# Writing the products of the last 24 maxima before the scores twice into their bank

## The chip, the cores and the metric

The program runs on all 8 cores of one Trainium2 chip, each with its own quarter of one sequence; nothing is exchanged between cores. The metric is the device time in microseconds of the slowest core. Each core has TensorE (PE, with its weight loads shown apart as PEld), VectorE (DVE), ScalarE (ACT), GpSimd (POOL) and the DMA queues; SP issues most transfers. The trace records the clock that TensorE was granted: 1.00 stands for 2.4 GHz and 0.50 for 1.2 GHz.

## The reference

One causal attention layer over 2 sequences of 2048 rows of width 256 with 16 heads, then a mixture of experts, a gated layer, and the mixture again, each on a normalised input and added to x. Cut to what matters here:

```python
def reference(...):
    x = batch                                              # (2, 2048, 256)
    n = layernorm(x)
    q, k, v = split(n @ (sigma_qkv / s(W_qkv, u_qkv) * W_qkv))   # s: spectral norm by one step
    att = softmax(where(causal, q @ k.T * 16 ** -0.5, -big))     # 16 heads of 16
    x = x + (att @ v) @ (sigma_proj / s(W_proj, u_proj) * W_proj)
    x = x + moe(layernorm(x))        # 8 experts, top 2, and a shared one of 512
    x = x + gated(layernorm(x))
    x = x + moe(layernorm(x))
```

## The kernel before

Each core takes 512 queries (every fourth row of one sequence) against the 2048 keys of that sequence. Engines are programmed one by one, each with its instructions in a fixed order, and they meet at semaphores; nothing reorders them. TensorE's program has four stages: the projections of queries, keys and values; a stretch in which the first maxima are taken (the prologue); 64 attention steps (4 groups of 4 heads, 16 steps each); and 40 rounds of expert work.

The softmax needs a maximum for each query. For each group of heads, TensorE multiplies queries and keys tile by tile: an item is one product of 97 rows by 128 queries by 512 keys, written as 128x512 into one of three banks in turn (`ring`, `RING = 3`), and VectorE then reduces it to one column of maxima (`take_max`: line 1294 where the tile meets the causal border, line 1297 elsewhere). An item's matmul waits until VectorE has reduced the item three places before it (`s_mx`). A group has 40 items and a "turn": once all 40 are reduced, VectorE takes the maxima over tiles (`mneg`, line 1279), TensorE transposes them into a bank (line 957), ScalarE copies them out (`mneg_t`, line 762) and sends them by DMA as one more row under the queries (`qp<-mneg_t`, semaphore `s_m`). Only then can the scores of that group begin (line 989, or 986 for the narrow steps at a group's end). The items of group g+1 are spread over the steps of group g (`SLOTS`), so the prologue holds group 0's 40 items, the first 8 items of group 1, and group 0's turn: 49 entries of the list `STREAM`, numbered from 0.

Entries 0 to 19 (`MAX0 = 20`) stand between the last projections. From entry 20 on this loop sets TensorE's order:

```python
last_values = {taken: 0, taken + 4: 1}
for i in range(taken, PROLOGUE):
    if i in last_values:
        project_values(KCH - 1, last_values[i])
    max_and_norm(i)
```

So the last two value projections (12 matmuls each, lines 872 to 874) stand ahead of entries 20 and 24. `max_and_norm` writes the item and, after entries 22 to 29, one of 8 back products that belong to the spectral norms (line 937): matrices of 128x128 times one column, two such products after entries 22 to 27 and four after entries 28 and 29 (the chip runs each as two instructions, so the trace shows 4 and 8). After entry 32 comes a small product that sums them (`sigmas`, line 944), which waits for VectorE's squares behind the maximum of entry 30. Entries 33 to 42 follow, then the turn (entry 43), then entries 44 to 48, then the first scores.

Of the kernel before, what the change touches and what calls it, by code (L numbers as in the profile page):

```python
# [6 lines left out]
P = 128  # L7
# [6 lines left out]
CH = 512  # L14
# [19 lines left out]
HPG = 4  # L34
# [4 lines left out]
MROW = PROW + 1  # L39
# [26 lines left out]
RING = 3  # L66
# [3 lines left out]
PROLOGUE = NBANK + 1 + AHEAD  # L70

EARLY = {2: (0, 2), 3: (4, 4), 4: (5, 5)}
MAX0 = sum(map(sum, EARLY.values()))


NBACK = 3 * KC + KC
SIG0 = MAX0 - sum(EARLY[NSEQ - 1]) + 1
SIG_BACK = {SIG0 + 11 + i: i for i in range(NBACK)}
# [49 lines left out]
def query_place(h):  # L128

    return h % 2 * (HPG // 2) + h // 2  # L130
# [6 lines left out]
def maxes_before(i):  # L137
    return sum(b != "turn" for _, b in STREAM[:i])
# [39 lines left out]
def build(nc, xk_in, xq_in, krow_in, live_in, wqkv_in, uqkv_in, sqkv_in, wproj_in, uproj_in, sproj_in,  # L178
# [11 lines left out]
    with ctx:  # L190
        def sb(name, shape, dt=f32, stack=ctx):
            return stack.enter_context(nc.sbuf_tensor(name, shape, dt))

        def sem(name):
            return ctx.enter_context(nc.semaphore(name))
# [74 lines left out]
        kp = sb("kp", [P, NPAIR, N], f32r, keys)  # L270
# [15 lines left out]
        qp = [sb(f"qp{i}", [P, HPG, QN], f32r, quer) for i in range(RING)]  # L286
# [86 lines left out]
        s_s1, s_mx, s_pm, s_mt, s_mts = (sem(n) for n in ("s_s1", "s_mx", "s_pm", "s_mt", "s_mts"))  # L373
# [495 lines left out]
        def _(pe):  # L869
# [76 lines left out]
            def max_item(i):  # L946
                g, b = STREAM[i]
                psum = ring[i % RING]
                if i >= RING:

                    if STREAM[i - RING][1] == "turn":
                        pe.wait_ge(s_mts, STREAM[i - RING][0] + 1)
                    else:
                        pe.wait_ge(s_mx, maxes_before(i - RING) + 1)
                if b == "turn":
                    pe.wait_ge(s_pm, g + 1)
                    pe.transpose(psum[0:HPG * QT, 0:P], mneg[:, :], ident[:, :]).then_inc(s_mt, 1)
                    return
                s, c, h = BANKS[b]
                if b == 0:  # L960
                    pe.wait_ge(s_ql[g], 2 * len(Q_PARTS) * 16)
                if g == 0:
                    pe.wait_ge(s_kl[c], 2 * len(K_PARTS) * 16)
                elif b == 0:
                    pe.wait_ge(s_kg[g], len(K_PARTS) * 16)
                pe.matmul(psum[:, :], qp[g % RING][0:MROW, query_place(h), s * P:(s + 1) * P],  # L966
                          kp[0:MROW, (HPG * g + h) // 2, c * CH:(c + 1) * CH], start=True, stop=True).then_inc(s_s1, 1)

            def scores(k, r):
                g, j = divmod(k, KT)  # L970
# [60 lines left out]
            def max_and_norm(i):  # L1031
                max_item(i)
                if i in SIG_BACK:
                    back_product(SIG_BACK[i])
                if i in SIG_PE:
                    sig_steps[SIG_PE[i]]()
# [26 lines left out]
            for k in range(NSTEP + LAG):  # L1063
                items = SLOTS[k] if k < NSTEP else []

                early = [i for i in items if STREAM[i] != (NG - 1, "turn")][:2]
                if k < NSTEP:
                    scores(k, 0)
                    for i in early[:1]:
                        max_item(i)  # L1070
                    scores(k, 1)
                    for i in early[1:]:
                        max_item(i)
                if k in HALF_OUT_AT:
                    if HALF_OUT_AT[k] == 0:

                        pe.wait_ge(s_mts, NG)
                    project_out(0, [HALF_OUT_AT[k]])
                if k == NSTEP + LAG - 1:
                    transposes(NSEQ)  # L1080
                if k >= LAG:
                    values(k - LAG)
                for i in items[len(early):]:
                    max_item(i)
# [551 lines left out]
```

## Time and profile before

| | |
|---|---|
| median of 3 runs | 416.74 us (416.69 to 422.12) |
| the profiled execution's own time | 416.16 us |
| its span, core 4, the slowest | 414.4 us |
| PE busy | 383.5 us (93%) |
| DVE busy | 270.1 us (65%) |
| ACT busy | 215.7 us (52%) |
| first score of core 4 | at 84.3 us |

The span is from the first to the last instruction of the slowest core; 1.76 us of the execution's time lie outside it. Busy time says what an engine did, not what the end waited for: that is read from the timeline of one stretch, where the idle time ahead of a row and its releaser stand in brackets. A busy PE need not stream at its peak: at the clock of 0.50 the same matmul takes about twice as long and is busy for all of it.

### The profile page before, as it was taken

The page shows a single profiled execution, that of the slowest core. Times are in us where ns is not written, and L with a number is a line of the kernel's source. Part 1 is how long each engine was busy: PE and PEld are TensorE (multiplying, and loading weights), DVE is VectorE, ACT ScalarE, POOL GpSimd, SP SyncE. Part 2 cuts the span into 40 slices and gives each one's busy share as a digit, 9 for nine tenths or more (in the row PEclk, how much of TensorE's full clock was granted, in tenths as well). Part 3 has the DMA queues.
Part 4 walks back from the last instruction along what each step waited for, and adds up shares of the span by engine and source line. Part 5 has one row for each costly group of instructions (what it writes and reads, how often), then busy time and mean ns, then how long its engine had stood idle before and what let it go on. Part 6 is the DMA issues. An engine that isn't in the chain of part 4 may idle for free.

```text
span 414.4 us, 7447 instructions; the slowest of 8 cores (408.1 to 414.4 us)
## 1 busy us (share of the span) xinstructions
PE 383.5 (93%) x2774; PEld 309.1 (75%) x2774; DVE 270.1 (65%) x658; ACT 215.7 (52%) x381; POOL 149.8 (36%) x215
## 2 busy tenths in 40 slices
PE   0769899899999999999889799999999999999996
PEld 0558679365455455455479699899999999999995
DVE  2476766988888888732546875486954769554433
ACT  3567510067777777778728353535445363543330
POOL 8273231414423624621647820031332314322231
PEclk9989987579999999989969899999999999999999
DMA  7766558089312002040091000000000000000000
GB/s 201 188 186 218 192 162 164 1 235 203 92 39 78 1 4 79 2 153 2 0 258 66 0 2 2 0 2 0 2 2 0 2 2 0 2 2 25 2 2 25
DMA packets 13927, 26.87 MB, mean 65 GB/s; under 512 B 3227, under 2 KB 7668, under 8 KB 13300
## 3 DMA queue, kind: packets, MB, share of 16 engines
q1 hardware_dynamic: 13282, 26.22, 22.9%
q8 instruction: 22, 0.36, 0.4%
q10 hardware_dynamic: 610, 0.18, 0.3%
q14 instruction: 13, 0.11, 0.1%
HBM read 18.99 MB, written 5.78 MB: 60 GB/s over the span
## 4 chain that ended last, share of the span: by engine, by line
PE 70%; DVE 15%; ACT 5%; DMA 4%; issue 3%; POOL 1%; SPq 1%; DVEq 0%; ACTq 0%
PE bank L966 9%; PE ps L872 8%; PE ps L873 8%; PE ps L874 8%; PE bank L1006 6%; PE bank L872 6%; PE ps L989 5%; PE bank L874 5%; PE bank L873 5%; DMA xs<-xk_in 4%; DVE part L1297 3%; PE ps L986 3%; PE ps L937 1%; DVE bank L1294 1%; PE bank L1152 1%
## 5 line engine op out<-in xcount | busy, mean ns | idle before, releaser
L872 PE MATMUL ps<-xtf,whi 128*128 128x256 f32 x320 | 91.4, 286 | 0.3 <-DVE hf L1533 0.3
L873 PE MATMUL ps<-xtf,whi 128*128 128x256 f32 x320 | 90.8, 284 | 0.0
L874 PE MATMUL ps<-xtf,w_lo 128*128 128x256 f32 x320 | 90.8, 284 | 0.0
L669 POOL TENSOR_TENSOR hh<-hf,hh 128x512 fp32r<-128x512 f32 x30 | 39.4, 1312 | 118.3 <-ACT hh L848 118.3
L966 PE MATMUL bank<-kp,qp 97*128 97x512 f32 x160 | 68.4, 468 | 3.5 <-DVE part L1297 1.8
L1297 DVE TENSOR_REDUCE part<-bank 128x1 f32<-128x512 f32 x96 | 61.4, 685 | 10.8 <-PE bank L966 10.6
L787 ACT ACTIVATE pr<-ps,exp_scale 128x1024 f32<-128x1024 f32 (+7 forms) x64 | 55.9, 924 | 20.6 <-PE ps L989 20.2
L872 PEld LDWEIGHTS ps<-xtf,whi 128*128 128x128 f32 x320 | 61.8, 193 | 0.9 <-DVE hf L1533 0.7
L873 PEld LDWEIGHTS ps<-xtf,whi 128*128 128x128 f32 x320 | 61.7, 193 | 0.0
L874 PEld LDWEIGHTS ps<-xtf,w_lo 128*128 128x128 f32 x320 | 61.6, 193 | 0.0
L1533 DVE SCALAR_TENSOR_TENSOR hf<-ps,b,sil 128x256 f32<-128x256 f32 x80 | 34.9, 478 | 39.2 <-PE ps L874 26.1
L848 ACT ACTIVATE hh<-hf 128x512 fp32r<-128x512 f32 x40 | 25.3, 632 | 65.9 <-DVE hf L1533 65.9
L966 PEld LDWEIGHTS bank<-kp,qp 97*128 97x128 f32 x160 | 31.6, 206 | 26.4 <-DVE part L1297 14.7
L574 POOL TENSOR_TENSOR w_lo<-w_raw,whi 128x256 fp32r<-128x256 f32 x60 | 44.5, 758 | 11.7 <-ACT whi L690 11.5
L1452 DVE SCALAR_TENSOR_TENSOR x<-bank,gate,x 128x256 f32<-128x256 f32 x80 | 34.9, 478 | 20.9 <-PE bank L874 20.8
L636 POOL TENSOR_SCALAR_AFFINE_SELECT pr<-pr 128x128 f32<-128x128 f32 x64 | 20.5, 323 | 76.4 <-ACT pr L787 59.9
L872 PE MATMUL bank<-whi,hh 128*128 128x256 f32 x160 | 47.3, 296 | 0.6 <-DVE x L1452 0.6
L1294 DVE CUSTOM_DVE_ANT_0 bank<-bank,mask_max 128x512 f32<-128x512 f32 x64 | 43.0, 712 | 6.8 <-PE bank L966 6.5
L838 ACT ACTIVATE sil<-ps,b 128x256 f32<-128x256 f32 x80 | 33.3, 467 | 26.4 <-PE ps L874 26.2
L873 PE MATMUL bank<-w_lo,hh 128*128 128x256 f32 x160 | 45.8, 286 | 0.0
L874 PE MATMUL bank<-whi,hh 128*128 128x256 f32 x160 | 45.7, 286 | 0.0
L989 PE MATMUL ps<-qp,kp 98*128 98x512 f32 (+7 forms) x128 | 36.9, 376 | 1.1 <-DMA qp<-mneg_t 0.5
(199 smaller groups left out, 670.3 us busy)
## 6 DMA issues: line engine op xcount, KB each, us to landing
w_raw<-wffn_in SPq DMA_DIRECT2D x10, 768.0 KB, 5.5
kp<-k_split SPq DMA_DIRECT2D x9, 512.0 KB, 10.6
k_split<-kst SPq DMA_DIRECT2D x8, 512.0 KB, 3.6
xs<-xk_in SPq DMA_DIRECT2D x4, 512.0 KB, 11.5
qp<-q_split SPq DMA_DIRECT2D x24, 64.0 KB, 5.1
kp<-kst SPq DMA_DIRECT2D x24, 64.0 KB, 2.1
q_split<-kst SPq DMA_DIRECT2D x2, 512.0 KB, 3.7
wq<-wqkv_in SPq DMA_DIRECT2D x3, 256.0 KB, 9.4
```

The costliest lines, as they stand in the source:

```text
L574: pool.tensor_tensor(piece_of(wlo, wd_lo, piece), piece_of(wraw, wd_raw, piece), piece_of(whi, wd_hi, piece).bitcast(f32), ALU.subtract).t ...
L669: pool.tensor_tensor(hh[u % HRING][1][:, :, :], hf[u % 2][:, :, :], hh[u % HRING][0][:, :, :].bitcast(f32), ALU.subtract).then_inc(s_hlo, 1)
L787: act.activation(pr[k % PRING][:, 2 * r:2 * r + 2, w0:CH], ps2[r][:, :, w0:CH], ACT.Exp, scale=exp_scale[:, 0:1]).then_inc(s_ex2, 1)
L872: pe.matmul(out_ap, lh, rh, start=start, stop=False)
L873: pe.matmul(out_ap, lh, rl, start=False, stop=False)
L874: return pe.matmul(out_ap, ll, rh, start=False, stop=stop)
L966: pe.matmul(psum[:, :], qp[g % RING][0:MROW, query_place(h), s * P:(s + 1) * P], kp[0:MROW, (HPG * g + h) // 2, c * CH:(c + 1) * CH], star ...
L989: mm = pe.matmul(ps2[r][:, s, c0:CH], keys_, qp[g % RING][0:ROWS, query_place(2 * r + s), c0:CH], start=True, stop=True)
L1294: dve.tensor_tensor_reduce(out=ring[i % RING][:, :], in0=ring[i % RING][:, :], in1=mask_max[:, :], scale=1.0, scalar=-3e38, op0=ALU.add, o ...
L1297: dve.tensor_reduce(part[g % 2][:, h, s, c:c + 1], ring[i % RING][:, :], AX.X, ALU.max).then_inc(s_mx, 1)
L1452: i = dve.scalar_tensor_tensor(xs_, py[u % 2][:, t * D:(t + 1) * D], gate[ph % 2][:, t, e:e + 1], xs_, ALU.mult, ALU.add)
L1533: i = dve.scalar_tensor_tensor(hf[u % 2][:, k, :], ps2[u % 2][:, 1, k * HALF:(k + 1) * HALF], b13[:, 1, KC * e + k:KC * e + k + 1], sil[u ...
```

## The change

In `max_item`, entries 24 to 48 of the list write their product twice into the same bank, from the same operands, with `start=True` both times, so the second write puts the same numbers over the first. Only the second one signals VectorE. Entry 43 is the turn, which has no product of this kind, so there are 24 added matmuls, each with its own weight load.

```diff
+TWICE = MAX0 + 4, PROLOGUE
...
-                pe.matmul(psum[:, :], qp[g % RING][0:MROW, query_place(h), s * P:(s + 1) * P],
-                          kp[0:MROW, (HPG * g + h) // 2, c * CH:(c + 1) * CH], start=True, stop=True).then_inc(s_s1, 1)
+
+                for _ in range(2 if TWICE[0] <= i < TWICE[1] else 1):
+                    mm = pe.matmul(psum[:, :], qp[g % RING][0:MROW, query_place(h), s * P:(s + 1) * P],
+                                   kp[0:MROW, (HPG * g + h) // 2, c * CH:(c + 1) * CH], start=True, stop=True)
+                mm.then_inc(s_s1, 1)
```

TensorE's instructions from entry 27 to the first scores stood so before (`bank<-kp,qp` are the items, `vn` the back products, `u2s` the sigmas, `mneg` the turn, `ps_0<-qp,kp` the scores):

```order
L966 MATMUL bank<-kp,qp 128x512
L937 MATMUL ps_0<-vn,wq 128x1 x2
L966 MATMUL bank<-kp,qp 128x512
L937 MATMUL ps_0<-vn,wp_raw 128x1 x4
L966 MATMUL bank<-kp,qp 128x512 x3
L944 MATMUL ps_0<-u2s,ones 128x2
L966 MATMUL bank<-kp,qp 128x512 x10
L957 MATMUL bank<-ident,mneg 16x128
L966 MATMUL bank<-kp,qp 128x512 x5
L989 MATMUL ps_0<-qp,kp 128x512 x2
```

Nothing else has moved. In the same place they now stand so, with line numbers shifted by the added lines:

```order
L969 MATMUL bank<-kp,qp 128x512 x2
L938 MATMUL ps_0<-vn,wq 128x1 x2
L969 MATMUL bank<-kp,qp 128x512 x2
L938 MATMUL ps_0<-vn,wp_raw 128x1 x4
L969 MATMUL bank<-kp,qp 128x512 x6
L945 MATMUL ps_0<-u2s,ones 128x2
L969 MATMUL bank<-kp,qp 128x512 x20
L958 MATMUL bank<-ident,mneg 16x128
L969 MATMUL bank<-kp,qp 128x512 x10
L993 MATMUL ps_0<-qp,kp 128x512 x2
```

Each item's row has twice its count; the back products, the sigmas, the turn and the scores keep their places, and the other engines' instructions and waits are the same.

## Rows read from the trace of the kernel before

**Rows 1.** All cores: span and mean granted clock of the two longest.
```profile
core 4: 414.4 us, clock 0.951
...
core 6: 413.2 us, clock 0.962
```

**Rows 2.** Windows, core 4: length, busy of five engines, granted clock, DMA.
```profile
68.00:70.00 2.00, 2.00 (x11) 1.90 (x10) 0.76 (x3) 0.00 (x0) 0.00 (x0) 0.50 0.95 148
...
78.00:80.00 2.00, 1.65 (x3) 0.57 (x2) 1.92 (x10) 0.00 (x0) 1.42 (x1) 0.50 0.00 0
...
88.00:90.00 2.00, 2.00 (x9) 1.35 (x9) 2.00 (x4) 1.43 (x2) 0.18 (x1) 0.95 1.05 213
```

**Rows 3.** Windows, core 6.
```profile
69.00:71.00 2.00, 2.00 (x18) 1.90 (x18) 1.44 (x4) 0.00 (x0) 0.00 (x0) 1.00 1.00 212
72.00:74.00 2.00, 1.51 (x5) 1.24 (x5) 1.85 (x7) 0.00 (x0) 0.00 (x0) 0.50 0.87 110
...
89.00:91.00 2.00, 2.00 (x12) 1.23 (x14) 2.00 (x4) 1.95 (x3) 0.31 (x1) 1.00 1.00 200
```

**Rows 4.** Timeline, TensorE, core 4: start, duration, what, idle before.
```profile
64.82 0.40 PE L966 MATMUL bank<-kp,qp 97*128 97x512 f32 x1
...
69.42 0.77 PE L966 MATMUL bank<-kp,qp 97*128 97x512 f32 x1
...
71.56 1.63 PE L966 MATMUL bank<-kp,qp 97*128 97x512 f32 x3
...
84.30 1.05 PE L989 MATMUL ps<-qp,kp 98*128 98x512 f32 x2
85.16 0.63 PE L966 MATMUL bank<-kp,qp 97*128 97x512 f32 x1
...
86.44 1.48 PE L966 MATMUL bank<-kp,qp 97*128 97x512 f32 x3
```

**Rows 5.** Timeline, TensorE, core 6: entries 27 to 29, then from 30 on.
```profile
67.72 0.48 PE L966 MATMUL bank<-kp,qp 97*128 97x512 f32 x1
...
68.41 0.48 PE L966 MATMUL bank<-kp,qp 97*128 97x512 f32 x1
...
69.54 0.48 PE L966 MATMUL bank<-kp,qp 97*128 97x512 f32 x1
...
70.67 0.96 PE L966 MATMUL bank<-kp,qp 97*128 97x512 f32 x3
72.49 0.59 PE L944 MATMUL ps<-u2s,ones 128*128 128x2 f32 x2 [0.86 <-DVE u2s L1257]
72.94 4.93 PE L966 MATMUL bank<-kp,qp 97*128 97x512 f32 x8
...
79.73 0.37 PE L957 MATMUL bank<-ident,mneg 128*16 128x128 f32 x1
...
83.12 1.06 PE L989 MATMUL ps<-qp,kp 98*128 98x512 f32 x2
```

**Rows 6.** Timeline, VectorE, core 6: entry 38, the group's maxima, the first steps.
```profile
77.41 0.69 DVE L1294 CUSTOM_DVE_ANT_0 bank<-bank,mask_max 128x512 f32<-128x512 f32 x1
...
79.31 0.27 DVE L1279 TENSOR_REDUCE mneg<-part 128x8 f32<-128x32 f32 x2
...
84.64 0.69 DVE L1297 TENSOR_REDUCE part<-bank 128x1 f32<-128x512 f32 x1 [0.38 <-PE bank L966]
...
89.00 1.89 DVE L1297 TENSOR_REDUCE part<-bank 128x1 f32<-128x512 f32 x3 [0.30 <-PE bank L966]
```

**Rows 7.** Timeline, VectorE, core 4: the group's maxima, the first steps.
```profile
80.49 0.27 DVE L1279 TENSOR_REDUCE mneg<-part 128x8 f32<-128x32 f32 x2
...
85.82 0.69 DVE L1297 TENSOR_REDUCE part<-bank 128x1 f32<-128x512 f32 x1 [0.38 <-PE bank L966]
87.10 4.28 DVE L1297 TENSOR_REDUCE part<-bank 128x1 f32<-128x512 f32 x7 [0.59 <-PE bank L966]
```

**Rows 8.** Timeline, SyncE's queue, core 6: the first issue that waits for `s_m`.
```profile
82.32 0.36 SPq L513 DMA_DIRECT2D wd_raw<-wd_in  x1
```

## The prediction, made before the changed kernel ran

> **What bounds the kernel now.** I read the list of cores first: core 4 sets the time with 414.4 us, core 6 is next with 413.2 [rows 1], and the change must shorten both to show in full. The slices of the page then show TensorE 93% busy, from the scores on almost without a break, so a microsecond won or lost before the first score should reach the end nearly whole. The change touches the stretch from about 65 to 84 us. The windows show what is odd there: on core 4 the granted clock falls to 0.50 by 68 us, among the back products, and is back only within 88 to 90 [rows 2]; on core 6 it still is 1.00 at 69 to 71, 0.50 at 72 to 74, and 1.00 at 89 to 91 [rows 3]. For some 17 to 20 us TensorE works at 1.2 GHz, on every core.
>
> What that costs is read from who waits. There are three parts. (a) Entries 24 to 29, among the back products: TensorE sets the pace. On core 6, at the full clock, one entry takes 68.41 - 67.72 = 0.69 us with two back products and 69.54 - 68.41 = 1.13 us with four [rows 5]; on core 4, at 1.2 GHz, the latter takes 71.56 - 69.42 = 2.14 us [rows 4]. (b) From entry 30 to the group's maxima VectorE sets it: its reductions of entries 38, 39 and 40 fill 77.41 to 79.31, 0.63 us each, with no idle time before them [rows 6], while TensorE needs 0.43 us of streaming for each even at 1.2 GHz. (c) From the maxima on TensorE is late again. The row of maxima has landed 82.32 - 79.31 = 3.01 us after `mneg` begins (SyncE's next load waits for that alone) [rows 6, 8], yet the first score starts at 83.12, 3.81 us after it [rows 5], because entries 44 to 48 stand ahead of it. In the first attention steps VectorE then waits for TensorE, four times on core 6 (0.38, the first, to 0.30, the last; 1.46 us in all) [rows 6], and twice on core 4 (0.38 and 0.59, 0.97 us) [rows 7]; after the clock is back these waits are gone or covered by work of the steps.
>
> **The price of one added product.** At 1.2 GHz three items in a row last 1.48 us and one 0.63 [rows 4], so each further one costs (1.48 - 0.63) / 2 = 0.43 us; at 2.4 GHz I take half, 0.22. A single item supports that: 0.40 at the full clock against 0.63 at half [rows 4], a difference of 0.23. The added weight load runs under the product ahead of it and costs nothing; if it did not, it would add some 0.1 us an entry, which I leave out. VectorE's, ScalarE's and the queues' work is the same. The loads that SyncE holds back until `s_m` move with the turn and feed work some steps later, so I cost their shift at nothing; a first step that had to wait for one would be late by that shift, at most about 2 us.
>
> **Part (a), entries 24 to 29.** The pace is TensorE's, so six added products lie bare. Core 6, whose clock was full here: entry 30 starts at 70.67 + 6 x 0.22 = 72.0 instead of 70.67, a loss of 1.3. On core 4 the clock fell in the middle. If it now lasts to the end of the back products, as on core 6, entry 24 at 64.82 is followed by four turns of 0.91 and two of 1.35, and entry 30 starts at 71.2 instead of 71.56, a gain of 0.4. If it falls where it did, entries 28 and 29 take 2.14 + 0.43 each and entry 30 starts at about 64.8 + 3.6 + 0.1 + 5.1 = 73.6, a loss of 2.0. I take the first, since the added products stream 512 columns where the fall came among products of one column; both ends stay in the range.
>
> **Does the clock fall at all?** On both cores it fell in or right behind the back products, and these stay. I take it that it still falls there, at about 71 to 72 us.
>
> **Part (b), at 1.2 GHz.** An entry now needs 2 x 0.43 = 0.85 us of TensorE against VectorE's 0.63 to 0.65, so TensorE sets the pace until the clock returns. Core 6: entries 30 to 32 run from 72.0 to 74.6; the sigmas, which before started 72.49 - 70.67 = 1.82 us after entry 30 and now 0.43 later than that, are ready at 74.3, so they don't wait; they take 72.94 - 72.49 = 0.45 [rows 5]. Entry 33 starts at 75.0 instead of 72.94, 2.1 late.
>
> When does the clock return? In the trace it came back in the first attention steps, with TensorE at work without a pause, within 88.2 - 84.3 = 3.9 us of the first score on core 4 (0.95 as the mean of 88 to 90 puts the rise near 88.2) and within about 6 on core 6 [rows 2 to 5]. Single entries at VectorE's pace did not bring it back: TensorE was busy 1.65 of 2 us at 78 to 80, and the clock 0.50 [rows 2]. Doubled entries at 1.2 GHz leave it no pause, which is nearest to the attention steps. So I put the return 4.5 us after entry 33, at 79.5 on core 6 and 78.7 on core 4. By then five more entries have run at 0.85, so entry 38 starts at 79.3 and VectorE reduces it from 80.2, against 77.41: 2.8 late. `mneg` follows 1.9 us later, at 82.1 instead of 79.31. At the full clock an entry takes 0.43 of TensorE, less than VectorE's 0.63, so the doubling then costs nothing.
>
> The Trainium skill's page "TensorE: Matmul & The Clock Gate", Part 1, states that the array's default state is throttled and that activity releases the throttle. The return on core 4 once TensorE worked without a pause agrees with it. Taken alone, it would have the added products hold the clock throughout; that is the first rival below.
>
> **Part (c), at 2.4 GHz.** Entries 44 to 48 go back to VectorE's pace, so the first score comes 3.2 us after `mneg` (the landing at 3.01 is the floor) instead of 3.81: 85.3 on core 6, 2.2 later than 83.12. Then VectorE's waits in the first steps go, 1.46: core 6 is behind by 0.75 us at the third step, and ends near 413.2 + 0.75 = 413.95.
>
> Core 4 by the same steps: entry 30 at 71.2, entry 33 at 71.2 + 2.55 + 0.45 = 74.2, entry 38 at 78.4, its reduction at 79.5, `mneg` at 81.4 against 80.49 [rows 7], the first score at 84.6 against 84.30, then 0.97 back: 414.4 - 0.65 = 413.75.
>
> **The sum.** The longest core is core 6 with about 413.95; with the 1.76 us outside the span that is 415.7 against this execution's 416.16. That execution lies 0.58 under the median of the runs shown, so on their scale I forecast 416.3: no change that can be told. About 2% (8 us) is what a measurement of this kernel tells from no change. The forecast's own range: if the clock returns right at entry 33, core 6 gains the 0.7 lost after it and ends where it was, and the time is about 415.6; if it falls early on core 4 (2.4 us worse than taken), that core ends at 416.15, which is 418.5 on the scale of the runs.
>
> **Rivals.**
>
> First, the clock never falls. For it: on core 6 the clock was still full at 69 to 71, among the back products [rows 3], and the added products give TensorE more to stream there. Against it: the one-column products remain and now take the same time as before between the items. Core 6 would lose 7 x 0.22 = 1.5 until entry 30 is written, nothing to VectorE after that, and gain 0.6 and 1.46: 412.65. Core 4 would gain 0.4, 0.6 and 0.97: 412.4. The time is 412.65 + 1.76 + 0.58 = 415.0.
>
> Second, slower: the clock falls and stays at 1.2 GHz until the scores. The place is entries 33 to 48, the price 0.85 an entry. Core 6: ten entries from 75.0 put the turn at 83.5 instead of 79.73, and five more and the transpose put the first score at 88.2 instead of 83.12, 5.1 late, with the waits of the first steps still there. The core ends at 418.3, the time is 420.6. It decides from the moment that unbroken doubled items don't count as the scores' products do. For it: the sigmas break the stream, and no row shows doubled items. Against it: the return on core 4 within 3.9 us of work without a pause, whose products are of the same size.
>
> Third, the clock falls in other places afterwards. Core 4's mean clock of 0.951 against core 6's 0.962 [rows 1] is 0.011 x 414 / 0.5 = 9 us more at half the clock, of which the stretch above holds about 3. So there are other falls, which need not come at the same places again; I allow up to 2 us either way for them.
>
> **How the numbers follow.** The forecast, 416.3, has a chance of 0.67; the clock that never falls, 415.0, 0.18; the clock that stays low, 420.6, 0.10; other falls 0.05. The range from 414.4 to 419.0 leaves out most of the second rival and the ends of the others, about 0.2. Every case lies within 8.3 us of 416.74, so the chance of no change is 0.97, of faster by over 2% 0.01, of slower by over 2% 0.02.
>
> **What would show it.** In the changed kernel's trace: turns of 0.91 and 1.35 us for entries 24 to 29 at the full clock; a window of 0.50 from about 71 that ends near 79 instead of 88 to 90; VectorE waiting for TensorE by about 0.2 us an entry within that window and not after it; the first score 3.2 us after `mneg`, and no waits of 0.38 and 0.59 in the first steps. No window of 0.50 before the scores makes the first rival right, one that lasts to 88 the second. The prediction is wrong in kind if VectorE's reductions get longer where two writes go into one bank, or if cores 4 and 6 don't carry the shift at 92 us to the end.

## The result: slower by 2.4%, and the profile after

The changed kernel takes 425.7 us (median of 4 runs, 424.15 to 427.48) against 416.72 of the kernel before in the same series; the ratio is 1.0238, with a 95% interval of 1.0195 to 1.0282: slower beyond doubt, though a slowing of just under 2% is inside the interval. The forecast was 416.3 with a range of 414.4 to 419.0. Here and below the ratios leave out executions that were over 1.5% above the fastest of their kernel, or in which the four cores of one half of the chip were over 1% longer than the others at a lower clock; the profiled executions of `doubled_from30` and `single_expert1_at_step9` are of this kind, so their cores are compared only with each other. The profiled execution took 425.5 us. The list of its cores shows that this is no even shift: three cores are at 411, five at 418 to 424.

```profile
core 0: 421.3 us, clock 0.951
core 1: 418.5 us, clock 0.962
core 2: 410.8 us, clock 0.975
core 3: 421.2 us, clock 0.951
core 4: 410.8 us, clock 0.979
core 5: 423.8 us, clock 0.952
core 6: 411.3 us, clock 0.978
core 7: 422.6 us, clock 0.950
```

Cores 4 and 6, on which the prediction rests [rows 1], are among the shortest here. In another of the four executions core 6 is the longest, with 422.4, so which cores lose changes from one execution to the next. The stretch that was changed is read first on core 6, and then on core 5, which ends last in this one.

**The changed stretch did nearly what was forecast.** The timeline of TensorE, core 6, answers to [rows 5]:

```profile
66.60 0.71 PE L969 MATMUL bank<-kp,qp 97*128 97x512 f32 x2
...
67.51 0.70 PE L969 MATMUL bank<-kp,qp 97*128 97x512 f32 x2
...
68.86 0.77 PE L969 MATMUL bank<-kp,qp 97*128 97x512 f32 x2
...
71.00 2.91 PE L969 MATMUL bank<-kp,qp 97*128 97x512 f32 x6
73.70 0.42 PE L945 MATMUL ps<-u2s,ones 128*128 128x2 f32 x2
73.98 7.99 PE L969 MATMUL bank<-kp,qp 97*128 97x512 f32 x20
...
85.47 0.70 PE L993 MATMUL ps<-qp,kp 98*128 98x512 f32 x2
```

An entry with two back products takes 67.51 - 66.60 = 0.91 us and one with four 68.86 - 67.51 = 1.35, the forecast's numbers. The next one with four, entry 29, takes 71.00 - 68.86 = 2.14, since the clock falls in it. The windows of core 6 answer to [rows 3]; the columns behind the busy times are the granted clock, the DMA share and GB/s:

```profile
69.00:71.00 2.00, 2.00 (x12) 1.89 (x11) 0.77 (x3) 0.00 (x0) 0.00 (x0) 0.59 0.92 149
...
77.00:79.00 2.00, 2.00 (x6) 1.52 (x6) 1.74 (x4) 0.00 (x0) 1.47 (x12) 0.50 0.02 4
79.00:81.00 2.00, 1.92 (x8) 1.16 (x6) 1.92 (x8) 0.00 (x0) 1.22 (x1) 0.85 0.00 0
```

The clock falls near 69.4 (0.59 as the mean of two microseconds) and is back near 79.6 (0.85), some nine microseconds earlier than before. VectorE on core 6 (to [rows 6]) has no idle time in the first attention steps any more, twelve reductions in one piece:

```profile
81.69 0.27 DVE L1283 TENSOR_REDUCE mneg<-part 128x8 f32<-128x32 f32 x2
...
84.10 7.32 DVE L1301 TENSOR_REDUCE part<-bank 128x1 f32<-128x512 f32 x12
```

**The loss comes 30 us later.** ScalarE splits the expert weights into two parts beside the attention steps, one piece of `w_raw` a step (`whi`, line 691; 690 before). The order is fixed, and step 10 of the first group holds the first piece of expert 1. On core 5 ScalarE's timeline shows it waiting there, with the exponentials of the steps queued behind:

```profile
111.94 0.90 ACT L783 ACTIVATE pr<-ps,exp_scale 128x768 f32<-128x768 f32 x1 [0.57 <-PE ps L990]
116.51 0.42 ACT L691 ACTIVATE whi<-w_raw 128x256 fp32r<-128x256 f32 x1 [3.66 <-DMA w_raw<-wffn_in]
116.83 1.35 ACT L783 ACTIVATE pr<-ps,exp_scale 128x640 f32<-128x640 f32 x2
```

TensorE runs out of probabilities to multiply, stands still, and the clock falls. Its timeline and the windows of core 5:

```profile
114.58 0.53 PE L1010 MATMUL bank<-pr,vt 128*32 128x192 f32 x8
117.66 0.58 PE L990 MATMUL ps<-qp,kp 98*128 98x256 f32 x1 [2.55 <-ACT pr L783]
```

```profile
114.00:115.00 1.00, 1.00 (x12) 0.48 (x11) 0.43 (x3) 0.00 (x0) 0.00 (x0) 1.00 0.54 131
115.00:116.00 1.00, 0.11 (x4) 0.00 (x0) 0.45 (x2) 0.00 (x0) 0.00 (x0) 1.00 0.05 19
116.00:117.00 1.00, 0.00 (x0) 0.00 (x0) 0.00 (x0) 0.49 (x2) 0.00 (x0) 1.00 0.01 1
117.00:118.00 1.00, 0.34 (x1) 0.34 (x2) 0.00 (x0) 1.00 (x2) 0.99 (x2) 0.50 0.00 0
...
122.00:130.00 8.00, 8.00 (x33) 5.05 (x31) 4.70 (x7) 3.84 (x5) 0.61 (x2) 0.50 0.20 49
130.00:138.00 8.00, 8.00 (x32) 4.87 (x32) 5.39 (x13) 3.45 (x5) 1.34 (x3) 0.53 0.26 76
138.00:146.00 8.00, 8.00 (x49) 4.29 (x47) 6.22 (x12) 6.38 (x10) 3.14 (x6) 1.00 0.06 25
```

2.55 us without work, then some 20 us at 1.2 GHz with TensorE busy all the time. By core (the wait from the view of waits between 95 and 125 us, the stretch from the granted clock):

| core | wait for expert 1, us | at 0.50 after 110 us | span, us |
|---|---|---|---|
| 0 | 4.0 | 113.9 to 134.4 | 421.3 |
| 1 | 2.4 | 117.1 to 130.8 | 418.5 |
| 2 | 0 | none | 410.8 |
| 3 | 3.6 | 118.9 to 132.6 | 421.2 |
| 4 | 1.4 | none | 410.8 |
| 5 | 3.7 | 117.0 to 137.5 | 423.8 |
| 6 | 2.0 | none | 411.3 |
| 7 | 3.0 | 117.4 to 134.5 | 422.6 |

The five cores with the stretch have a mean span of 421.5, the three without it 411.0. Before, no core had one there, the waits were 0 to 0.5 us on seven cores, and 1.9 on core 6, which the trace of before had shown all along (ScalarE's timeline, core 6, before):

```profile
111.72 0.42 ACT L690 ACTIVATE whi<-w_raw 128x256 fp32r<-128x256 f32 x1 [1.91 <-DMA w_raw<-wffn_in]
```

**Why expert 1 is late.** SyncE waits for `s_m` of the first group, which comes when the row of maxima has landed, and only then issues the down projection's weights, expert 0, the keys and queries of later groups, and expert 1, in this order. SyncE's queue on core 5, before and after:

```profile
84.36 0.36 SPq L513 DMA_DIRECT2D wd_raw<-wd_in  x1
...
93.05 0.42 SPq L491 DMA_DIRECT2D w_raw<-wffn_in  x1
```

```profile
87.75 0.36 SPq L514 DMA_DIRECT2D wd_raw<-wd_in  x1
...
95.83 0.42 SPq L492 DMA_DIRECT2D w_raw<-wffn_in  x1
```

The first load starts 3.39 us later on this core, and the first score, which waits for the same row, 2.66 us later (87.87 instead of 85.21). What follows keeps the DMA engines full for some 20 us. Core 5 before, by windows:

```profile
89.00:93.00 4.00, 4.00 (x18) 2.58 (x20) 3.82 (x7) 3.24 (x4) 0.40 (x2) 0.89 1.01 265
...
105.00:109.00 4.00, 4.00 (x30) 2.00 (x33) 3.34 (x7) 2.74 (x6) 1.81 (x4) 1.00 0.99 238
```

With a share of 1 a late start is not caught up, and expert 1, the last large load, comes at the end of it. But a later row by itself would move the steps as far as the loads. What has changed is the time from the issue of the first held load to the moment at which ScalarE is free for the first piece of expert 1. On core 5 it was 111.46 - 84.36 = 27.10 us before, when the piece needed no wait (ScalarE's timeline):

```profile
111.46 0.41 ACT L690 ACTIVATE whi<-w_raw 128x256 fp32r<-128x256 f32 x1
```

Now it is 116.51 - 3.66 - 87.75 = 25.10. Over the eight cores it was 26.9 to 27.6 us and is 25.0 to 25.3. Expert 1 landed 27.7 to 29.4 us after that issue on the four cores that waited before, and 26.8 to 29.1 on the seven that wait now. Of the 2.2 us that are lost, some 0.6 come from the first score, which follows the issue by 0.1 to 0.4 us instead of 0.8. The rest comes from the first steps, which no longer run at 1.2 GHz: from the first score to that moment it takes 24.8 to 25.0 us instead of 26.1 to 26.8. So the gain of the change used up the room that this load had.

### The profile page after: what moved, and what is told of

It is laid out like the page before. It is cut to its first block, busy times and chain, and to the rows that moved or that the text cites. A ratio compares the mean times of both kernels' runs of the same rounds, so it can differ in the third digit from the quotient of the medians.

```text
span 423.8 us, 7495 instructions; the slowest of 8 cores (410.8 to 423.8 us)
## 1 busy us (share of the span) xinstructions
PE 388.2 (92%) x2798; PEld 312.8 (74%) x2798; DVE 270.6 (64%) x658; ACT 215.7 (51%) x381; POOL 150.0 (35%) x215
## 4 chain that ended last, share of the span: by engine, by line
PE 64%; DVE 12%; DMA 10%; ACT 6%; issue 3%; SPq 2%; POOL 1%; DVEq 0%; ACTq 0%
PE bank L969 9%; PE ps L873 8%; PE ps L875 8%; PE ps L874 8%; PE bank L873 5%; DMA w_raw<-wffn_in 5%; PE bank L1010 5%; PE bank L874 5%; PE bank L875 5%; DMA xs<-xk_in 4%; PE ps L993 4%; PE ps L990 2%; ACT pr L788 2%; DVE part L1301 1%; PE bank L1156 1%
## 5 line engine op out<-in xcount | busy, mean ns | idle before, releaser
L969 PE MATMUL bank<-kp,qp 97*128 97x512 f32 x184 | 75.1, 468 | 3.1 <-DVE part L1301 1.6
L849 ACT ACTIVATE hh<-hf 128x512 fp32r<-128x512 f32 x40 | 25.3, 632 | 65.9 <-DVE hf L1537 65.9
L969 PEld LDWEIGHTS bank<-kp,qp 97*128 97x128 f32 x184 | 37.8, 218 | 25.6 <-DVE part L1301 13.1
L637 POOL TENSOR_SCALAR_AFFINE_SELECT pr<-pr 128x128 f32<-128x128 f32 x64 | 20.7, 326 | 79.5 <-ACT pr L788 62.0
L873 PE MATMUL bank<-whi,hh 128*128 128x256 f32 x160 | 46.7, 292 | 1.9 <-DVE x L1456 1.9
L875 PE MATMUL bank<-whi,hh 128*128 128x256 f32 x160 | 45.2, 283 | 0.0
L993 PE MATMUL ps<-qp,kp 98*128 98x512 f32 (+7 forms) x128 | 37.9, 384 | 0.8 <-ACT pr L788 0.5
```

The costliest lines, as they stand in the source:

```text
L873: pe.matmul(out_ap, lh, rh, start=start, stop=False)
L875: return pe.matmul(out_ap, ll, rh, start=False, stop=stop)
L969: mm = pe.matmul(psum[:, :], qp[g % RING][0:MROW, query_place(h), s * P:(s + 1) * P], kp[0:MROW, (HPG * g + h) // 2, c * CH:(c + 1) * CH], ...
L993: mm = pe.matmul(ps2[r][:, s, c0:CH], keys_, qp[g % RING][0:ROWS, query_place(2 * r + s), c0:CH], start=True, stop=True)
```

## The experiments

The theories in the expectations are these. L: the loads that wait for `s_m` are late for the steps that need them, ScalarE waits for expert 1, TensorE pauses, and the clock falls; L1 puts the loss mainly down to that fall. D: the doubled products themselves cost the time. N: without the trouble with the loads the doubling is neither a gain nor a loss. G: without it the doubling is a gain. Ratios are to the kernel before on the same chip.

| run | median of all, us | ratio (95% interval) |
|---|---|---|
| doubled_loads_free | 424.02 | 1.0212 (1.0145 to 1.0279) |
| single_loads_free | 423.72 | 1.0191 (1.0125 to 1.0256) |
| single_loads_late | 427.4 | 1.0296 (1.0204 to 1.0388) |
| doubled_expert1_first | 417.42 | 1.0015 (0.9975 to 1.0054) |
| single_expert1_first | 416.22 | 1.0017 (0.9982 to 1.0052) |
| doubled_from30_expert1_first | 416.01 | 1.0003 (0.996 to 1.0047) |
| doubled_24to29_expert1_first | 417.0 | 1.0041 (1.0011 to 1.0072) |
| doubled_from30 | 422.71 | 1.0147 (1.008 to 1.0214) |
| doubled_pause_filled | 421.27 | 1.0128 (1.001 to 1.0246) |
| doubled_split_later | 420.62 | 1.0125 (1.0058 to 1.0191) |
| single_expert1_pushed | 414.54 | 0.9886 (0.9789 to 0.9983) |
| single_expert1_pushed_little | 416.52 | 0.9947 (0.9898 to 0.9996) |
| single_expert1_pushed_again | 416.98 | 0.9973 (0.9937 to 1.0008) |
| single_expert1_at_step8 | 416.6 | 0.9985 (0.9937 to 1.0033) |
| single_expert1_at_step9 | 422.35 | 1.0103 (1.0053 to 1.0152) |
| single_expert1_at_step10 | 425.03 | 1.0165 (1.0103 to 1.0227) |
| single_others_late | 416.55 | 0.9981 (0.9954 to 1.0008) |

**The loads freed from the wait**, in the changed kernel and in the one before:

```diff
-            sp.wait_ge(s_m[0], 16)
             sp.wait_ge(s_tr, NSEQ)
```

> The changed kernel, in which SyncE no longer holds the loads of the first experts and of the later keys back until the row of maxima has landed (its wait on s_m for group 0 is left out; the other two waits stay). Theory L (late loads): the doubled entries delay the maxima by 2 to 3 us, with them these loads, expert 1 lands 3 to 4 us after ScalarE wants it, TensorE pauses, and its clock is 0.50 for 14 to 20 us. With the loads early no core has a stretch of 0.50 near 114 to 137 us, all cores look like cores 2, 4 and 6 of the changed kernel (410.8 to 411.3 us), and the time is 412.5 to 414, about 2 to 3 us under the kernel before. Theory D (the doubling itself): the added products cost the clock later, whatever the loads do, or their time is carried to the end; the stretches near 114 to 137 stay on about half the cores and the time is 422 to 427.

> The kernel before, with the same wait of SyncE left out: the control. Theory L: in the kernel before expert 1 lands just in time on most cores and up to 2 us late on one (core 6), with no stretch of 0.50 behind it, so early loads win 0 to 2 us: 414.5 to 416.7. Theory D says nothing of it; if the earlier loads cost time by themselves (they share the DMA engines with group 1's keys and with the row of maxima), it shows here as more than 417.

Both are slower by 2%. What L expected of them (412.5 to 414 and 414.5 to 416.7) missed, and this was no clean test. No core waits for expert 1 and no clock falls at 114 to 137 us, but the row of maxima, a transfer of 8 KB, now lands late, while the loads fill the DMA engines (a share near 1 from 80 to 96 us on core 0). TensorE's timeline, core 0, of the doubled one:

```profile
94.29 1.19 PE L992 MATMUL ps<-qp,kp 98*128 98x512 f32 x2 [6.56 <-DMA qp<-mneg_t]
```

The maxima were taken from 83.84 on, so the first score comes 10.45 us after them instead of some 3.8. In that pause the clock falls on all eight cores of the doubled kernel, for 6.8 to 10.2 us from about 90 us on; in the single kernel it stays at 0.50 until 93 to 96 us. The wait that makes expert 1 late has a purpose: it keeps the DMA engines free for that row.

**The loads late, the products single.** In the kernel before, the held loads wait for the first scores instead:

```diff
-            sp.wait_ge(s_m[0], 16)
+            sp.wait_ge(s_s2, 2)
```

> The kernel before, without any doubled product, in which SyncE holds the same loads back until the first step's scores are written (s_s2 at 2) instead of until the row of maxima has landed: about 3 us later, as in the changed kernel. Theory L: expert 1 lands 2 to 4 us late, cores pause near 112 us and several have a stretch of 0.50 behind it; the time is 422 to 428, as slow as the changed kernel or slower. Theory D: only the pause itself is added, without the clock's fall, 417 to 420.

This kernel has no doubled product and is as slow as the changed one, which D can't explain (its ratio rests on two executions, 428.02 and 427.93; all four took 423.0 or more). The time from the first held load to ScalarE's need of expert 1 is 23.8 to 24.4 us here. Core 5, where ScalarE waits 5.7 us, by windows:

```profile
112.00:114.00 2.00, 0.00 (x0) 0.00 (x0) 0.00 (x0) 0.00 (x0) 0.00 (x0) 1.00 0.06 22
...
116.00:120.00 4.00, 3.89 (x23) 2.14 (x24) 1.38 (x2) 1.83 (x5) 1.22 (x5) 0.50 0.01 2
```

**Expert 1 ahead of the keys of groups 2 and 3**, with the doubling, without it, and with either part of it (`MAX0 + 10` is entry 30):

```diff
             load_expert(0)
+            load_expert(1)
             for g in range(2, NG):
...
-            load_expert(1)
             sp.dma_start(b13[:, :, :], b13_in).then_inc(s_ffnc, 16)
```

> The changed kernel, with the load of expert 1 moved ahead of the keys of groups 2 and 3 in SyncE's order, the wait on s_m kept. Theory L: expert 1 lands some 10 us earlier, ScalarE never waits for it, no stretch of 0.50 near 114 to 137, and the time is 412.5 to 414.5; the keys of groups 2 and 3 are wanted only after 140 us and can be later. Theory D: 422 to 427 as before.

> The kernel before with the load of expert 1 moved ahead of the keys of groups 2 and 3: the control to the same order with doubled entries (417.42 us). Theory N (nothing in it): apart from the loads the doubling delays the first scores by about 2 us and wins about 1.4 back in the first steps; this kernel is then as fast as the doubled one or up to 2 us faster, 414.5 to 417. Theory G (a hidden gain): the higher clock at the first scores is worth 1 to 3 us that only the late loads hid; this kernel is then 418 to 420.

```diff
-TWICE = MAX0 + 4, PROLOGUE
+TWICE = MAX0 + 10, PROLOGUE
```

> Doubled from entry 30 on only, so not among the back products, with expert 1 first. By the steps of the prediction the 1.3 us that the six bare products cost among the back products are saved, the clock still falls near 70 and returns near 78, and the group's maxima come 1 to 1.5 us earlier than with all 24 doubled. Theory N: 414.5 to 416.5; theory G: 412.5 to 414.5, faster than any other.

```diff
-TWICE = MAX0 + 4, PROLOGUE
+TWICE = MAX0 + 4, MAX0 + 10
```

> Doubled only at entries 24 to 29, among the back products, with expert 1 first: that part alone. By the prediction each costs 0.22 us bare at the full clock: turns of 0.91 and 1.35 us, entry 30 about 1.3 us later; after that nothing, with the clock at 0.50 from about 71 to the first steps as in the kernel before. 1.0 to 1.5 us over the single kernel with expert 1 first: 415.5 to 418. If the added products hold the clock through the stretch, no 0.50 near 70 to 85 us and a time under that kernel's.

With one load issued earlier, no core waits for expert 1, and in the time of the slowest core the whole change costs nothing that can be told: 1.0015. Core 7, where the profile's span is the longest (415.0), by windows, has a steady clock and a busy TensorE where core 5 above had stood still:

```profile
114.00:116.00 2.00, 2.00 (x26) 1.15 (x22) 1.37 (x4) 0.99 (x4) 0.62 (x2) 1.00 0.02 4
```

The expected 412.5 to 414.5 was too low: G falls. N holds for the slowest core; the mean span of all cores in the executions that the ratio uses is 412.8 us against 411.1 of the kernel before, so the average core does lose 1.7 us. Entries 24 to 29 are what it pays for. Their ratio of 1.0041 can't be told from the 1.0017 of the single kernel in the same order, since the intervals overlap, but the mean core is at 412.6 us against 410.8, which is 1.8 longer. With the other products alone it is at 410.7: they cost nothing that shows, and win nothing.

**Entries 24 to 29 single, the loads in their old order:**

> Doubled from entry 30 on only, SyncE's order as in the changed kernel. Theory L: the maxima, and with them the loads, come about 1.3 us earlier than in the changed kernel and 1.3 later than before, so expert 1 is late by some 1 to 2.5 us instead of 2 to 4; the long stretch of 0.50 behind it comes on fewer cores, and the time lies between, 416 to 424, with executions of both kinds. If instead each doubled entry has a price of its own that is carried to the end, 18 of 24 give 423 to 424.5 in every execution.

Slower by 1.5%, with falls at 115 to 132 us on cores 3, 4, 6 and 7, where ScalarE waits 2.5 to 3.3 us. The time from the first held load to ScalarE's need of expert 1 is 25.7 to 25.9 us on seven cores and 25.0 on core 7, between the kernel before and the changed one, and so is the loss.

**The pause filled.** In the changed kernel one item of step 12 is written 14 times, which adds some 13 x 0.22 = 2.9 us of products where TensorE had stood still:

```diff
+FILL = max(i for i in SLOTS[12] if STREAM[i][1] != "turn")
...
-                for _ in range(2 if TWICE[0] <= i < TWICE[1] else 1):
+                for _ in range(14 if i == FILL else 2 if TWICE[0] <= i < TWICE[1] else 1):
```

> The changed kernel, loads as there, and the last item ahead of the place where TensorE pauses (the one of step 12 of group 0) is written 14 times into its bank instead of once, some 2.8 us of products at the full clock, on every core, late load or not. Expert 1 is as late as in the changed kernel. Theory L1 (the clock's fall is most of the price): the pause is filled, the stretch of 0.50 near 114 to 137 us is gone or rare, and the time is about 415 to 419 although every core now does 2.8 us more work. Theory L2 (the pause itself and the late load are the price, the clock only shows it): 423 to 428, no better than the changed kernel.

On core 1 expert 1 is about as late as on the worst cores above (its row of the waits) and the clock holds (its windows):

```profile
ACT whi L694 <- DMA w_raw<-wffn_in: 3.6, 1, 3.6
```

```profile
116.00:117.00 1.00, 1.00 (x6) 0.82 (x5) 0.00 (x0) 0.09 (x1) 0.00 (x0) 1.00 0.06 11
...
120.00:124.00 4.00, 4.00 (x38) 2.45 (x37) 3.17 (x5) 2.24 (x4) 0.92 (x3) 1.00 0.22 65
```

No core falls. The longest is 419.4 instead of 423.8 in spite of the added work, yet the median of 421.3 misses the expected 415 to 419. So the fall is a large part of the loss of the slowest core and not all of it. The mean span of all cores says more: 416.73 us against 410.76 of the kernel before in the same series, 6.0 longer. The fill is 2.9 of that by the price of a product, and the doubling 1.7 by the run with expert 1 early. As an estimate from these, some 1.4 us are left for the waits, whose mean in the profile is 1.8: without the fall a wait costs about its own length.

**The split of that piece one place later**, in the next group:

```diff
-PREP_STEPS = [KT * g + j for g in range(NG - 1) for j in range(2, 11)][:KC + 4 * PIECES] + ...
+PREP_STEPS = [KT * g + j for g in range(NG - 1) for j in range(2, 11) if KT * g + j != 10][:KC + 4 * PIECES] + ...
```

> The changed kernel with SyncE's order untouched, but ScalarE and GpSimd split the first piece of expert 1 (and each later piece up to expert 4) one place later in their list, so that step 10 of group 0 has none and expert 1's first piece comes at step 2 of group 1, some 10 us later. Expert 1's load still lands at 111 to 117 us. Theory L: a late load that nobody waits for costs nothing; no pause, no stretch of 0.50 there, 415 to 418, as with expert 1 loaded first (417.42). If the late loads cost by themselves (the DMA engines or memory, not ScalarE's wait), 422 to 426.

The pause and the fall near 115 us are gone, but all later pieces have moved too, and the clock falls in a new place near 179 us on cores 0, 1, 2, 5 and 7. Core 7, windows:

```profile
178.00:180.00 2.00, 1.20 (x14) 0.72 (x18) 0.00 (x0) 1.10 (x2) 1.32 (x5) 0.79 0.00 0
180.00:184.00 4.00, 4.00 (x27) 2.96 (x27) 0.00 (x0) 0.84 (x2) 1.80 (x3) 0.50 0.46 130
```

A miss for the repair (415 to 418 were expected), and it doesn't tell the theories apart. The chain of core 7 shows which piece makes the new pause: the last one, which now stands at step 10 of group 2, where none stood. ScalarE splits it at 176.04, GpSimd takes its second part from 176.54 to 177.26 and then comes late to its own work of the step (`rdb`, `pr`), for which TensorE waits 1.11 us until 178.80. Core 3 has the same wait and keeps its clock; why is open.

**Expert 1 alone late, by a copy.** So far all held loads had moved together. In the kernel before, a copy from memory to memory that nothing reads goes ahead of expert 1 (1024 columns are 512 KB; 384 in the second run):

```diff
+            sp.dma_start(spare[:, :], wffn_in[7][:, 0:1024]).then_inc(s_spare, 16)
             load_expert(1)
```

> The kernel before the change, products single and every load where it was; only ahead of the load of expert 1 SyncE issues one more transfer that nothing reads: 512 KB of a later expert's weights, copied from memory to memory. At the some 200 GB/s of this stretch it takes about 2.6 us and pushes expert 1 back by that, and nothing ahead of it. In the kernel before, ScalarE's split waits 0 to 0.5 us for expert 1 on seven cores and 1.9 on core 6. Late loads (my theory): the waits become 2.6 to 3.1 us, 4.5 on a core like 6; most cores pass the 2.4 us from which the clock fell in the changed kernel; clock 0.50 for 14 to 20 us from about 112 on four cores or more, spans there 417 to 423, time 420 to 425. The rival, that another of the held loads (down projection, expert 0, keys, queries) or the doubled stream itself cost the time: 415 to 418, no stretch at 0.50 between 110 and 135.

> The same with a copy of 192 KB instead of 512, about 1.0 us. Late loads, with a clock that falls from about 2.4 us of wait on: waits of 1.0 to 1.5 us on most cores and 2.9 on a core like 6, so a fall on none to two cores; the time is 414 to 417 where no core falls and 418 to 421 where one does. If the cost grew evenly with the wait instead of by a fall, every core would be longer by about 1 us, and the time 416.5 to 418.

> The kernel of the run with the copy of 512 KB once more, with more rounds, since its 0.9886 with an interval to 0.9983 was the only ratio clearly under 1. No theory here says why an added transfer that nothing reads should shorten the time: ScalarE's waits were 0 to 2.0 us there against 0 to 1.9 in the kernel before. I expect chance: 0.995 to 1.003, that is 414 to 418. A real gain would show as 0.985 to 0.993.

The copy hardly held expert 1 back: ScalarE's waits are 0 to 2.2 us, no clock falls there, and the 420 to 425 expected with 512 KB did not come. So these runs don't test a late expert 1. The 0.9886 of four runs did not return in twelve (0.9973), and nothing shows that it was more than chance.

**Expert 1 alone late, by a wait**, for the scores of step 8, 9 or 10 (18, 20 and 22):

```diff
+            sp.wait_ge(s_s2, 18)
             load_expert(1)
```

> The kernel before the change, products single and all loads where they were; only the load of expert 1 is held by SyncE until the scores of attention step 8 are written (about 105.2 us on a core like 6, instead of an issue near 91). Alone on the queues it should land some 6 us later, at 111 to 111.5, where ScalarE wants it at 109.8: a wait of 1.5 to 2 us on every core. A fall of the clock from about 2.1 to 2.4 us of wait on: no fall, cores 410 to 415, time 414 to 418. A cost that grows evenly with the wait: 417 to 419.

> The same, held until the scores of step 9 (about 106.9 us): landing near 112.8, a wait of about 3 us on every core, as in the changed kernel. If expert 1's lateness alone costs the time: clock 0.50 for 14 to 20 us from about 112 on five or more cores, spans there 417 to 423, time 421 to 426. If the doubled products or the other held loads are needed for it: 416 to 419, with no such stretch. A cost of the wait alone, without a fall: 419 to 420.

> The same, held until the scores of step 10 (about 108.7 us): a wait of about 5 us on every core. With the fall: on all eight cores, time 423 to 428, so only some 2 us more than with step 9. A cost that grows evenly with the wait: 421 to 422, and no fall.

This is the clean test: everything but one load is where it was. With step 8 ScalarE waits 0 to 1.0 us, the clock holds on all cores, and the ratio is 0.9985. With step 10 it waits 3.2 to 5.0 us, the clock falls on all eight, for 17.1 us, and the ratio is 1.0165. The cores' mean span in the two profiles is 411.8 and 421.0, so a fall with its wait costs a core 9 us on average. Core 6 with step 10, ScalarE and windows:

```profile
111.74 0.42 ACT L691 ACTIVATE whi<-w_raw 128x256 fp32r<-128x256 f32 x1 [3.16 <-DMA w_raw<-wffn_in]
```

```profile
110.00:112.00 2.00, 0.84 (x11) 0.22 (x9) 0.76 (x2) 0.26 (x1) 0.00 (x0) 1.00 0.66 215
112.00:114.00 2.00, 1.11 (x12) 0.61 (x12) 0.45 (x1) 1.56 (x4) 1.30 (x3) 1.00 0.05 6
114.00:116.00 2.00, 2.00 (x17) 1.30 (x14) 0.93 (x2) 1.05 (x2) 0.61 (x2) 0.62 0.03 2
116.00:120.00 4.00, 4.00 (x17) 2.36 (x15) 2.02 (x3) 1.60 (x3) 0.31 (x1) 0.50 0.34 91
```

With step 9 the waits are 1.4 to 2.8 us, on the edge, and three cores fall: 2 (2.3), 5 (2.8) and 7 (2.5), with spans of 421.4, 414.9 and 418.2; the other five have 409.6 to 414.0. Core 0 has nearly core 2's wait and pause, and keeps its clock. Core 0, then core 2, ScalarE's row and the windows of the pause and after it:

```profile
112.91 0.42 ACT L691 ACTIVATE whi<-w_raw 128x256 fp32r<-128x256 f32 x1 [2.33 <-DMA w_raw<-wffn_in]
```

```profile
112.00:114.00 2.00, 0.84 (x11) 0.22 (x9) 0.76 (x2) 1.09 (x3) 0.59 (x1) 1.00 0.19 55
...
118.00:120.00 2.00, 2.00 (x16) 1.33 (x15) 1.71 (x4) 1.81 (x2) 0.00 (x0) 1.00 0.52 145
```

```profile
114.17 0.42 ACT L691 ACTIVATE whi<-w_raw 128x256 fp32r<-128x256 f32 x1 [2.29 <-DMA w_raw<-wffn_in]
```

```profile
114.00:116.00 2.00, 0.82 (x9) 0.43 (x5) 0.50 (x3) 1.82 (x4) 1.07 (x3) 1.00 0.05 10
...
118.00:120.00 2.00, 2.00 (x13) 1.18 (x12) 1.33 (x2) 0.37 (x1) 0.41 (x2) 0.50 0.11 30
```

The expectation of five or more cores with step 9 missed, because the waits came out shorter than the 3 us that it took.

**All the others late, expert 1 ahead of the keys**, products single:

```diff
-            sp.wait_ge(s_m[0], 16)
+            sp.wait_ge(s_s2, 2)
...
             load_expert(0)
+            load_expert(1)
             for g in range(2, NG):
```

> The kernel before with the held loads some 3 us later, as in the earlier run of single products and late loads (1.0296), but with expert 1 issued ahead of the keys of groups 2 and 3. If expert 1 is the only one of them whose lateness costs anything: 414 to 419, no stretch at 0.50 between 110 and 135. If the keys, the queries, expert 0 or the down projection are part of it: 421 to 428.

No core waits for expert 1, and the ratio is 0.9981, against 1.0296 with the old order: of the held loads only expert 1 costs anything by coming some 3 us later.

## Why the prediction was wrong

The failed step is the one sentence on the loads: "The loads that SyncE holds back until `s_m` move with the turn and feed work some steps later, so I cost their shift at nothing; a first step that had to wait for one would be late by that shift, at most about 2 us." They do move with the turn, and the scores with them, so the shift alone costs nothing. But the DMA engines are full until expert 1 has landed, and the work that needs it is near its edge: core 6 already waited 1.91 us. What the sum books as gain, 0.6 us between the maxima and the score and 1.46 in the first steps, brings that work nearer to the loads by the same amount (2.2 us measured), and the sum gives this no cost. In its place the runs showed a wait of 2.4 to 4.0 us on five cores, with a fall of the clock that makes it some 10 us (421.5 against 411.0 here, 421.0 against 411.8 in the test of one load alone). The bound of 2 us left that fall out. That this wait and its fall alone make such a loss is shown without any doubled product, by holding expert 1 to step 10 (1.0165).

The other steps, on cores 6 and 4:

- The price of an added product at the full clock (0.22) gave turns of 0.91 and 1.35 us, which is what the timeline shows.
- The clock fell at 69.4 on core 6, earlier than the forecast 71 to 72, so that entry 29 took 2.14 us instead of 1.35. It came back at 79.6 (79.5 forecast).
- `mneg` came at 81.69 on core 6 and 81.37 on core 4 (82.1 and 81.4 forecast), the first score at 85.47 and 85.10 (85.3 and 84.6). From `mneg` to the score it took 3.78 and 3.73 us, not 3.2: the row of maxima landed 3.66 and 3.35 us after `mneg`, later than the floor of 3.01 that was taken from before, and on core 4 the score came only behind the doubled entries 44 to 48, 0.38 us after the row.
- That these times lie so near the forecast is in part luck. Core 6 began entry 24 at 63.95 instead of 65.75 and core 4 at 63.83 instead of 64.82, though nothing ahead of it was changed. Counted from entry 24 the first score came after 21.52 us on core 6 and 21.27 on core 4, where the forecast gives 19.55 and 19.78.
- VectorE's waits in the first steps went, as forecast.
- By that the two cores were to end at 413.95 and 413.75. They end at 411.3 and 410.8, two to three under it. One profile each doesn't say why; both entered the stretch earlier, and both have fewer stretches at 0.50 behind 140 us than before (3.4 us each, against 10.2 on core 6 and 13.6 on core 4).
- For the doubling alone the time was right: with expert 1 issued earlier it is 417.42, in the range. The cost was a little low: the average core loses 1.7 us where core 6 was given 0.75 and core 4 a gain of 0.65.

The rivals: the first, a clock that never falls, and the second, one that stays low until the scores, are both out by the windows. The third, "the clock falls in other places afterwards", is the kind that came true, with 0.05 and "up to 2 us either way". It was sized from falls that were there, not from a wait that could make a new one. And the prediction followed the two longest cores of before, while the time of the profiled execution was set by cores 0, 3, 5 and 7, which it does not name.

The Trainium skill's page "TensorE: Matmul & The Clock Gate", under "HAM oscillation — how this bites in real kernels", tells of a kernel whose matmuls wait for a transfer between stretches of work and go on at the throttled clock. Core 5's windows from 115 to 138 us agree with it: 0.11 and 0.00 busy, then 0.50.

## What to carry to other kernels

When a change moves a semaphore, or speeds up the work behind one, list everything that is issued behind it and compare, for each transfer, the time from its issue to its first reader before and after. A shift that both share costs nothing; faster work in between takes room away. Where the DMA share stays at 1 the transfer can't follow, and an idle time in brackets behind such a transfer on any core says that the room is used up. A wait that stops TensorE has a second price in the clock, here 9 to 10 us on average for both where the wait was 2.4 us or more, so it isn't bounded by its own length. Read all cores for it, since the one that ends last after the change may be one that had just enough room before.

## What the runs showed that was not expected

- Nearly equal waits (2.33 and 2.29 us) and equal work of TensorE in the two microseconds around them (0.84 and 0.82) left the clock at 1.00 on one core and at 0.50 on another. In the other profiles with the old order of loads no core fell after a wait of up to 2.2 us, and every one did from 2.4 us on where nothing filled the pause; what decides between is open.
- A row of 8 KB sent by ScalarE's queue took 9.3 us to land beside the bulk loads that were issued ahead of it, where the other groups' rows took 1.8.
- With all the products doubled, the first row of maxima took 2.3 us (core 4) and 2.7 (core 5) to land instead of the 1.8 of the other groups. Why is open.
- The added products behind entry 30 brought the clock back some ten microseconds earlier (0.50 for 6.8 us on six cores, where it was 17 to 20.5 before) and won nothing that shows: doubled from 30 on, with expert 1 early, the ratio is 1.0003 (0.996 to 1.0047).
